# Residual of seven token tiles kept in DRAM and read back into freed columns of X3T, instead of turned back by matmuls

**Profiler page.** The page is one execution under the profiler, slowest core; times in us unless marked ns, Lnnn a source line. Parts: engine busy times, 40 slices in busy tenths (PEclk is TensorE's granted clock), DMA queues, the critical chain, the costliest instruction groups (busy, mean ns, idle before and its releaser), DMA issues.

```text
span 1900.5 us, 32165 instructions; the slowest of 8 cores (1898.0 to 1900.5 us)
## 1 busy us (share of the span) xinstructions
PE 1851.5 (97%) x11464; PEld 940.1 (49%) x11464; DVE 663.8 (35%) x1502; ACT 697.5 (37%) x1027; POOL 138.1 (7%) x269
## 2 busy tenths in 40 slices
PE   5999999999999999999999999999999999999997
PEld 2444455555555555555544444444565444444454
DVE  0497733333333333333410111110773122220167
ACT  2453566656665656566610111110572000000034
POOL 2100100000000000000010000000011000100000
PEclk9999999999999999999999999999999999999999
DMA  9986172222222222222284444443587544444326
GB/s 146 169 141 102 17 118 46 46 46 46 46 46 46 46 47 51 49 46 46 35 142 77 77 78 78 78 77 79 175 188 116 89 82 79 77 80 81 61 111 244
DMA packets 46664, 161.62 MB, mean 85 GB/s; under 512 B 5296, under 2 KB 7984, under 8 KB 46512
## 3 DMA queue, kind: packets, MB, share of 16 engines
q0 software_dynamic: 37008, 125.91, 40.5%
q1 hardware_dynamic: 9504, 33.66, 5.2%
HBM read 268.66 MB, written 16.78 MB: 150 GB/s over the span
## 4 chain that ended last, share of the span: by engine, by line
PE 95%; DMA 2%; issue 1%; DVE 1%; ACT 0%; POOL 0%; DVEq 0%; ACTq 0%; POOLq 0%
PE ps L549 46%; PE ps L392 23%; PE ps L477 7%; PE ps L454 6%; PE ps L346 5%; DMA XO<-xt 2%; PE ps L492 1%; PE ps L612 1%; PE ps L429 1%; PE ps L568 1%; PE ps L628 1%; PE ps L421 1%; PE ps L640 1%; PE ps L505 1%; PE ps L404 1%
## 5 line engine op out<-in xcount | busy, mean ns | idle before, releaser
L392 PE MATMUL ps<-XO,RING 128*128 128x512 bf16 x2048 | 540.4, 379 | 0.0
L797 ACT ACTIVATE PRB<-ps,ST 128x512 bf16<-128x512 f32 (+2 forms) x640 | 411.3, 644 | 272.3 <-PE ps L454 268.6
L549 PE MATMUL ps<-RING,X3T 128*128 128x512 bf16 x2048 | 457.0, 379 | 0.0
L549 PE MATMUL ps<-RING,AT 128*128 128x512 bf16 x1992 | 434.2, 379 | 0.1
L549 PEld LDWEIGHTS ps<-RING,X3T 128*128 128x128 bf16 x2048 | 198.9, 98 | 233.4
L549 PEld LDWEIGHTS ps<-RING,AT 128*128 128x128 bf16 x1992 | 193.8, 98 | 229.1 <-issue 0.2
L392 PEld LDWEIGHTS ps<-XO,RING 128*128 128x128 bf16 x2048 | 189.5, 98 | 149.8 <-issue 7.6
L477 PEld LDWEIGHTS ps<-KV,PRB 128*128 128x128 bf16 x2304 | 183.2, 98 | 149.4 <-issue 0.6
L477 PE MATMUL ps<-KV,PRB 128*128 128x129 bf16 x2304 | 235.9, 221 | 0.2 <-DVE PRB L1049 0.2
L454 PE MATMUL ps<-QT,KV 128*128 128x512 bf16 (+3 forms) x768 | 229.3, 326 | 0.5 <-DVE KV L1026 0.5
L816 ACT ACTIVATE AU<-ps 128x512 bf16<-128x512 f32 x64 | 38.2, 597 | 353.1 <-PE ps L549 353.1
(11 more groups left out here) (147 smaller groups left out, 1184.5 us busy)
## 6 DMA issues: line engine op xcount, KB each, us to landing
RING<-wq POOLq DMA_DIRECT2D x64, 512.0 KB, 6.2
RING<-wo POOLq DMA_DIRECT2D x64, 512.0 KB, 6.1
RING<-wb POOLq DMA_DIRECT2D x64, 512.0 KB, 6.2
out<-OUT SPq DMA_DIRECT2D x17, 512.0 KB, 2.8
XT<-xt POOLq DMA_DIRECT2D x16, 512.0 KB, 24.8
STG<-xq SPq DMA_DIRECT2D x16, 512.0 KB, 6.0
XQR<-xq SPq DMA_DIRECT2D x16, 512.0 KB, 4.5
XO<-xt POOLq DMA_DIRECT2D x15, 512.0 KB, 25.0
```

Of the source, the lines that this page charges most:

```text
L392: ins = e.matmul(out=self.bk(banks[half]), lhsT=self.RING[:, col:col + 128], rhs=self.XO[:, 16384 * half + 512 * ic:16384 * half + 512 * ( ...
L549: ins = e.matmul(out=self.bk(b), lhsT=A[:, a:a + 128], rhs=self.RING[:, off + 512 * c:off + 512 * (c + 1)], start=(start and c == 0), stop ...
L797: e.activation(out=self.PRB[:, pb:pb + tot], in_=self.bk(J % 2, 0, tot), func=AF.Exp, bias=self.st(24 + h % 3), scale=ISQ).then_inc(self.s ...
```

**Starting point.**

- median of 3 runs: 1902.05 us
- the profiled execution's own time: 1902.09 us
- its span, slowest core: 1900.5 us
- spans of the 8 cores: 1898.0 to 1900.5 us
- TensorE busy: 1851.5 us, 97% of the span
- VectorE, ScalarE busy: 35%, 37% of the span
- mean DMA rate: 85 GB/s

**Task.**

```python
x = x + _layernorm(attention(_layernorm(x)))
x = x + _layernorm(ffn(_layernorm(x)))        # the change acts on the x that this line adds
# ffn(y) = y @ W_base.T + b_base + expert_out(y)
```

**Modification.** Once x of a tile is whole in AU, SyncE writes it (1 MB, rows of 8 KB) to a tensor in DRAM, for tiles 0 to 6. VectorE's first write of a tile into FU waits for that store. In og 7, when tile t's last matmul has ended, SyncE reads the tile's x back into the columns of X3T that the tile's x had held; those lie as 32 stretches of 128 elements (256 B) in every partition. VectorE's last addition then takes x from X3T in SBUF instead of from PSUM. The turning matmuls are gone. The read of tile t+1 stands in SyncE's order behind the stores of pieces 0 and 1 of tile t.

```diff
+        self.x3_h = nc.dram_tensor("x3", [7, 128, D], BF16).ap()
...
+    def x3_place(self, t, c, n):
+        return AP(self.X3T, 1024 * c + 128 * t, [[32768, 128], [1024, n], [1, 128]])
...
+    def load_x3(self, e, t):
+        e.wait_ge(self.l_put[t], 16)
+        e.wait_ge(self.s_lora, 57 + t)
+        e.dma_start(out=self.x3_place(t, 0, 32), in_=self.x3_h[t]).then_inc(self.l_get[t], 16)
 def sync
-        for n in range(24):
+        for n in range(28):
+            t, k = divmod(n, 4)
             e.wait_ge(self.s_add, n + 1)
-            self.load_xq(e, n + 8)
+            if n < 24:
+                self.load_xq(e, n + 8)
+            if k == 3:
+                e.dma_start(out=self.x3_h[t], in_=self.AU[:, 4096 * t:4096 * (t + 1)]).then_inc(self.l_put[t], 16)
+        self.load_x3(e, 0)
         for n in range(32):
             t, k = divmod(n, 4)
+            if t < 6 and k == 2:
+                self.load_x3(e, t + 1)
             e.wait_ge(self.s_sum, n + 1)
             e.dma_start(out=self.out_h[...], in_=self.stage(n)).then_inc(self.l_out[n % 7], 16)
 def pe_layer, og 7
-                if u in (1, 2) and t >= 2:
-                    self.pe_back(e, t - 2, u + 1)
-                if t == 7 and u >= 4:
-                    self.pe_back(e, 6, u - 4)
-                elif t >= 1 and u in (4, 6):
-                    self.pe_back(e, t - 1, u // 2 - 2)
 def dve_lora
         if (t, og) == (7, 0):
             e.wait_ge(self.s_kept, 1)
+        elif og == 0:
+            e.wait_ge(self.l_put[t], 16)
 def dve_sum
-        e.wait_ge(self.s_back, n + 1)
-        e.tensor_tensor(out=self.stage(n), in0=self.FU[:, off:off + 1024], in1=self.PP[BACK[n % 3]][:], op=ALU.add).then_inc(self.s_sum, 1)
+        e.wait_ge(self.l_get[t], 16)
+        e.tensor_tensor(out=AP(self.stage_of(n)[0], self.stage_of(n)[1], [[4096, 128], [128, 8], [1, 128]]),
+                        in0=AP(self.FU, off, [[32768, 128], [128, 8], [1, 128]]), in1=self.x3_place(t, 8 * k, 8),
+                        op=ALU.add).then_inc(self.s_sum, 1)
```

More of the change, by code:

```diff
@@ L56 @@
 UPB = (0, 1, 6, 7)
-BACK = (0, 1, 3)
 def x_item(n):
@@ L141, in __init__ @@
         self.l_out = [sem(f"l_out{i}") for i in range(7)]
+        self.l_put = [sem(f"l_put{i}") for i in range(7)]
+        self.l_get = [sem(f"l_get{i}") for i in range(7)]
         self.s_kv, self.s_xsum, self.s_sqsum, self.s_col = sem("s_kv"), sem("s_xsum"), sem("s_sqsum"), sem("s_col")
@@ L165, in __init__ @@
         self.s_agg3, self.s_std3, self.s_sc3, self.s_ya, self.s_yv = sem("s_agg3"), sem("s_std3"), sem("s_sc3"), sem("s_ya"), sem("s_yv")
-        self.s_back, self.s_sum = sem("s_back"), sem("s_sum")
+        self.s_sum = sem("s_sum")
     def bk(self, b, off=0, n=512, rows=128):
@@ L197, in xq_place, with stage_of @@
         return (self.STG if t % 2 else self.XQR)[:, 1024 * k:1024 * (k + 1)]
+    def stage_of(self, n):
+        k = n % 7
+        return (self.STG, 1024 * k) if k < 3 else (self.OUT, 1024 * (k - 3))
     def stage(self, n):
-        k = n % 7
-        return self.STG[:, 1024 * k:1024 * (k + 1)] if k < 3 else self.OUT[:, 1024 * (k - 3):1024 * (k - 2)]
+        t, off = self.stage_of(n)
+        return t[:, off:off + 1024]
+    def x3_place(self, t, c, n):
+        return AP(self.X3T, 1024 * c + 128 * t, [[32768, 128], [1024, n], [1, 128]])
     def route_place(self, t):
@@ L629, in pe_lora @@
                  start=False, stop=True).then_inc(self.s_lora, 1)
[L631 to L641, removed]
     def pe_layer(self, e):
```

**Forecast.** The prediction took VectorE's waits for late reads in the last tiles as the bound: 7 x 4.5 = 31 us, less 2 us from the turning matmuls, plus 0 to 3 us for stores, giving 1931 us, range 1906 to 1968.

**Effect.** The kernel now needs 1.9% more time.

The changed kernel takes 1938.82 us (1937.75 to 1940.17, 4 runs) beside 1902.05 us: ratio 1.0192, 95% interval 1.0172 to 1.0212, so some 36.5 us slower. A fourth run of the kernel before, 2228.76 us, lay in the chip's slower state; like every such run it is left out of the times here. The profiled execution took 1937.75 us; its span is 1936.2 us on the slowest core, and the cores spread from 1925.4 to 1936.2 us, where they had lain within 2.5 us.

What follows compares the result with a forecast made beforehand.

Steps and rivals of the forecast that it cites:

- Little to gain from TensorE: Last 75 us: removing 12.3 us of turning matmuls gains about 2 us, then VectorE and ScalarE set the pace.
- The read lands too late: Og 7: read lands after 11 to 12 us, VectorE could add at 6.65 us; 4.5 us more per tile, 31 us.
- the stretch: Reads in og 7: each 256 B stretch holds a DMA engine some 35 ns, 256 per engine, 9 us a read.
- one store ahead of the read in the queue: Og 7: with 1.5 us fixed and a store ahead, the 9 us read lands after 11 to 12 us.
- The stores cost 0 to 3 us: Around 1340 to 1410 us: 7 MB of written copies fall where DMA is already busy, costing 0 to 3 us.
- 29 net: Og 7: late reads cost 7 x 4.5 = 31 us, less 2 us gained without the turning matmuls.

**Why the direction and the total were right, and two terms of the sum were not.**

**The main cause.** Turning x back by matmuls held 12.3 us of the chain at the end of the kernel, and without it the kernel is only some 3 us faster (1898.3 us beside 1901.4 with the turning matmuls taken out and nothing in their place). Keeping x in DRAM cost DMA time in two stretches where the DMA engines had little to spare. With the stores alone added to the kernel before it took 1916.4 us beside 1900.8, 15.6 us more; with the reads alone in place of the turning matmuls it took 1918.8 us beside 1900.8, 18.0 us more with the gain of 3 us already in it. Together they make the change: 33.6 of some 36.5 us, and the product of the two ratios, 1.0183, lies inside the interval of the change's ratio.

**Little to gain from TensorE: right.** The prediction said that VectorE and ScalarE would set the pace once the turning matmuls were gone, and that about 2 us would be won. With the matmuls taken out and nothing in their place some 3 us were won, and a tile of the last output group (og 7), which goes tile by tile, took 8.26 us on VectorE instead of 8.92.

**The read lands too late: right, its size too large and its reason half of it.** The prediction let each read land after 11 to 12 us, 9 us of them for 256 stretches of 256 B per DMA engine at an estimated 35 ns each, and charged 7 x 4.5 = 31 us, since each read is issued only behind the sums of the tile before.

The size: the reads landed after a median of 8.3 us. In the run with the reads alone VectorE waited 28.5 us for them, but 8.7 us of that it had waited for ScalarE anyway (as it did with the matmuls taken out and nothing in their place), so 19.8 us were new, 2.8 us a tile and not 4.5. The term that was too large is the stretch: a read with no store beside it kept the engines busy for 4.7 us, 18 ns per stretch and not 35. Read in rows of 8 KB it kept them busy for 3.1 us, and the loss fell only from 18.0 to 12.5 us, so the short stretches are not the main reason.

The reason: in the changed kernel the chain does run as the prediction had it, a read of 7.4 to 9.0 us, two additions, the issue of a store, the next read, 10.4 to 11.8 us a tile. But this order is not the only bound. With each read issued ahead of the stores of the tile before, the reads landed after 10.8 us instead of 8.5, the DMA engines went from 90% to 101% busy, and the time fell by 4 to 6 us only. Beyond one store ahead of the read in the queue the prediction left out that the read shares the engines: in og 7 each tile also stores 2.1 MB, with the read that is 3.15 MB, and at the 270 to 280 GB/s that these runs show it takes 11 to 12 us, against a loop of 8.3 us. How much each bound would cost without the other stays open: SyncE, too, was held up to 8.1 us by the issue of one store when the reads came early, and no run has both the early issue and rows of 8 KB.

The profile before did not give this away. From 1835 to 1889 us, within og 7, its DMA engines were 62% busy at 249 GB/s:
```profile
1835.00:1889.00 54.00, 52.08 (x390) 29.57 (x388) 43.49 (x62) 26.25 (x18) 0.00 (x0) 1.00 0.62 249
```
Half as many bytes again make 93% of a tile of 8.92 us, which would still have fitted. Reads and stores together got fewer bytes out of busy engines: 270 GB/s at 90% is 300 GB/s of busy time, where 249 GB/s at 62% is 402. Whether the engines themselves or the memory behind them set that, no run separates.

**The stores cost 0 to 3 us: wrong.** They were given that because the DMA engines were "already busy"; that should have been the argument for a cost. Between 1345 and 1405 us before, the engines were 76 to 83% busy, which left 12.6 us; at the 317 GB/s of busy time with which x was loaded there (263 GB/s at 83%) that is room for some 4 MB, an estimate, and the stores are 7.3 MB. Just behind, from 1405 to 1435 us, the engines were full with the dense layer's weights. With the stores they were 95% busy or more from 1345 us on, the loads of x for the last tile landed up to 36.8 us after issue, TensorE stood 13.9 us, and its granted clock was 0.50 (1.2 GHz) in the stretch of that pause, so that twelve matmuls took 5.18 us and not 2.75. With the stores alone added to the kernel before it took 1916.4 us, the same waits in its trace. It is not the order in SyncE's queue: with the stores on ScalarE's queue it took 1926.6 us. How much of the delay comes from the weights' loads rather than from the stores themselves was not tried.

**The total.** 1931 us predicted, 1938.8 us measured: og 7 was priced 11 us too dear (29 net, against 18.0) and the stores 13 to 16 us too cheap, and the two nearly cancel. That the total came so near is luck; it does not vouch for the terms.

**What to carry to other kernels.**

Before data is moved from an engine to a trip through DRAM, take the DMA engines' share and GB/s of the stretches where the write and the read fall, and add the bytes: here 7.3 MB into room for some 4, and half as many bytes again on engines already 62% busy. Scaling the share is too hopeful where reads join stores: 93% by that sum, but 11 to 12 us a tile measured against a loop of 8.3. A transfer that nobody waits for still costs when the loads beside it have deadlines, above all right before a stretch in which the engines are full. And before work is taken off the engine that ends the chain, look for the next loop under it: 12 us of TensorE's chain were worth 3.

**What was not expected of the hardware.**

The short stretches have a price on the queue that issues them. With rows of 8 KB SyncE issued each of its 32 stores of the result in 0.33 to 0.34 us; with stretches of 256 B a single store issued behind a read took up to 5.1 us, and up to 8.1 us when the reads were issued earlier (the slowest core of each run).

A full DMA engine has no one rate: at a share of 1.01 to 1.03 the engines moved 159 GB/s of weights (1405 to 1420 us before), 280 GB/s of reads in stretches with stores beside them (the reads issued earlier), and 327 GB/s of stores and loads of x (1375 to 1390 us after).

Moving the seven stores to a second queue made the kernel 10 us slower with the same bytes (1926.6 and 1916.4 us). The stores were also issued later there, the last of them by 18 us, so the queue by itself is not shown to be the cause.
